# A Mamba, attention and mixture-of-experts layer: first loads on two queues, fills by SP, shared block copies, the last row's mask on PE, rows split five and three, norm steps a beat each

**Trace summary.** The page is one execution under the profiler, slowest core; times in us unless marked ns, Lnnn a source line. Parts: engine busy times, 40 slices in busy tenths (PEclk is TensorE's granted clock), DMA queues, the critical chain, the costliest instruction groups (busy, mean ns, idle before and its releaser), DMA issues. The chain is left out here.

```text
span 1012.6 us, 18279 instructions
## 1 busy us (share of the span) xinstructions
PE 773.1 (76%) x5398; PEld 519.5 (51%) x5398; DVE 641.9 (63%) x1553; ACT 487.9 (48%) x1006; POOL 459.2 (45%) x595
## 2 busy tenths in 40 slices
PE   5879788887265365988899898999778887898720
PEld 3656565665243233444445454545325886898620
DVE  3788888987234473777767776858542564456653
ACT  3565555463145002656555555645635453454553
POOL 1333323333231011234553535444657788887773
PEclk9998988899677555999988999979968999999755
DMA  1000000000166531223442433220142222224422
GB/s 41 20 22 27 6 26 27 27 11 17 42 199 204 156 116 45 68 70 93 122 120 85 115 93 97 73 77 23 37 133 68 62 69 65 63 67 139 137 74 59
DMA packets 96846, 75.76 MB, mean 75 GB/s; under 512 B 15687, under 2 KB 87731, under 8 KB 96750
## 3 DMA queue, kind: packets, MB, share of 16 engines
q1 hardware_dynamic: 90990, 62.83, 22.6%
q0 software_dynamic: 5760, 11.77, 3.4%
HBM read 44.49 MB, written 25.25 MB: 69 GB/s over the span
## 5 line engine op out<-in xcount | busy, mean ns | idle before, releaser
L1618 ACT ACTIVATE pb<-psB 128x512 f32<-128x512 f32 (+1 forms) x352 | 191.9, 559 | 230.3 <-PE psB L2040 213.0
L1721 DVE TENSOR_REDUCE mx<-psB 128x1 f32<-128x384 f32 (+3 forms) x352 | 208.4, 634 | 91.7 <-PE psB L2022 82.2
L1570 POOL TENSOR_SCALAR_AFFINE_SELECT pb<-pb 128x512 f32<-128x512 f32 x128 | 81.1, 638 | 179.4 <-ACT pb L1618 177.2
L2020 PE MATMUL psB<-kx,qx 72*128 72x384 bf16 (+3 forms) x512 | 145.5, 335 | 21.4 <-DMA kx<-k_parts 19.6
L2040 PE MATMUL psB<-qx,kx 75*128 75x256 bf16 (+3 forms) x512 | 133.4, 322 | 33.5 <-DMA qx<-mparts 29.3
L2125 PE MATMUL psB<-hT_e,w1t 128*128 128x128 f32 x624 | 89.1, 288 | 30.0 <-ACT hT_e L1648 23.2
L2022 PE MATMUL psB<-hide,ident 128*128 128x128 bf16 x512 | 109.1, 238 | 0.0
L2055 PE MATMUL psB<-pb,vx 128*32 128x512 f32 (+3 forms) x1024 | 105.1, 487 | 2.8 <-POOL pb L1570 2.8
L2040 PEld LDWEIGHTS psB<-qx,kx 75*128 75x128 bf16 x512 | 46.1, 103 | 108.7 <-ACT pb L1618 52.4
L2125 PEld LDWEIGHTS psB<-hT_e,w1t 128*128 128x128 f32 x624 | 79.8, 200 | 34.7 <-ACT hT_e L1648 26.0
L2143 PE MATMUL psB<-w2s,gT 128*128 x624 | 88.2, 288 | 1.6 <-ACT gT L1653 1.6
(11 more groups left out here) (238 smaller groups left out, 1401.6 us busy)
## 6 DMA issues: line engine op xcount, KB each, us to landing
qx<-q_parts SPq DMA_DIRECT2D x96, 96.0 KB
kx<-k_parts SPq DMA_DIRECT2D x96, 96.0 KB
hin<-slots SPq DMA_DIRECT2D x78, 65.0 KB
ys<-results SPq DMA_DIRECT2D x16, 256.0 KB
q_parts<-qpart SPq DMA_DIRECT2D x8, 384.0 KB
k_parts<-kpart SPq DMA_DIRECT2D x8, 384.0 KB
xin<-in_L_attn_X SPq DMA_DIRECT2D x8, 256.0 KB
x_rows<-x1o SPq DMA_DIRECT2D x8, 256.0 KB
```

The costliest lines, as they stand in the source:

```text
L1570: nc.gpsimd.affine_select(out=pb[step % PBUF][:, :, 0:P], in_=pb[step % PBUF][:, :, 0:P], compare_op=ALU.is_ge, fill=0.0, base=0, pattern= ...
L1618: nc.scalar.activation(pb[step % PBUF][:, h0:h0 + heads, 0:width], src, ACT.Exp).then_inc(exp_ready, 2 if u == NEXP - 1 else 1)
L1721: nc.vector.tensor_reduce(mx[:, h0:h0 + heads, qt], ps[:, S_BANK + u % banks, 0:heads * width].rearrange("p (h n) -> p h n", n=width), AX. ...
L2020: nc.tensor.matmul(out, qx[q][0:QK_ROWS, h0 + j, qt * P:(qt + 1) * P], kx[q][0:QK_ROWS, h0 + j, 0:width], start=True, stop=False)
```

**Starting point.**

- median of 3 runs: 1005.32 us
- lowest, highest: 998.30, 1010.81 us
- profiled execution: 1014.31 us
- its span in the trace: 1012.6 us
- mean granted PE clock: 0.864
- busy share PE, PEld: 76%, 51%
- DVE, ACT, POOL: 63%, 48%, 45%

**Computes.**

```python
def _L0_attn_ref(X, ...):                     # Mamba2 block, D_INNER 256, D_STATE 64, 4 heads of 64
    zxbcdt = X @ W_in.T
    z, xBC, dt = jnp.split(zxbcdt, ...)
    dt = softplus(dt + dt_bias); xBC = silu(conv(xBC) + conv_b)
    ...
    h = h * dA_t + dBx_t; y = einsum(h, C_t)  # the scan over 512 positions
    ...
    return y_normed @ W_out.T + X
def _L0_ffn_ref(x, ...):
    q, k, v = split(x @ w_qkv)                # 16 heads of 8
    attn = softmax(where(causal, q @ k.T / sqrt(8), min))
    h = layernorm(x + (attn @ v) @ w_o, g1, b1)
    probs = softmax(h @ wg); topv, topi = top_k(probs, 2)     # 8 experts, 2 of them per token
    w = topv / topv.sum() at topi
    h1 = gelu(h @ w1[e] + bb1[e]); y = h1 @ w2[e] + bb2[e]    # 128 -> 512 -> 128
    return layernorm(h + sum_e w[e] * y[e], g2, b2)
x = _layernorm(x + _L0_attn_ref(x, ...))      # called x1 below
x = _layernorm(x + _L0_ffn_ref(x, ...))
```

**Modification.** Nothing of what is computed changes. The parts are:

1. *x1b* is computed in the Mamba stage by POOL (`shift`, from x1 in SBUF, behind the step `xw_step(row, 2)` of the next row) and stored by SP there; the projection stage has neither, and its loads wait for PE's transposition alone.
2. *First loads.* SP issues row 0's twelve q transfers; ACT issues row 0's twelve k transfers and row 1's 24, ahead of its first wait.
3. *Fills* are direct transfers of SP, which reads the address of a fill with a `value_load`. Those of the first part stand ahead of the loads of w1 in row 7, those of the second part in beats 29 to 36.
4. *Block copies.* Even tiles' copies stay with POOL, odd ones go to DVE, behind its bias and result of the beat. A fifth early beat is added in slot 39 of row 7, since an odd tile is copied a beat after its offset is read.
5. *Last row.* In row 7 PE adds the mask itself (one more product of `hide` with the identity for each head of a unit), POOL does no `affine_select`, and `pv` waits for the exponents.
6. *Split.* Rows 0 to 4 make the first part (47 tiles), rows 5 to 7 the second (31). The plan stays in row 7.
7. *Norms.* Each step has a beat of its own (15 beats); "moments" becomes "stats" and "close", ACT's norms are done in halves a beat apart; a norm starts each 4.5 beats.

```diff
--- before.py
+++ after.py
...
+            def store_x1b(b):
+                sp.wait_ge(x1b_ready, b + 1)
+                sp.dma_start(x1b_rows[b], x1b[b % 2][:, :, :]).then_inc(x1b_used[b % 2], 16)
...
+                if not first:
+                    store_x1b(it * 2 + p - 1)
...
+            def shift(b):
+                if b == 0:
+                    pool.wait_ge(b2_loaded, 16)
+                pool.wait_ge(x1_ready, b + 1)
+                if b >= 2:
+                    pool.wait_ge(x1b_used[b % 2], 16 * (b // 2))
+                nc.gpsimd.tensor_tensor(x1b[b % 2][:, :, :], x1[b % 2][:, :, :], b2b[:, :].unsqueeze(1).broadcast_to([P, TILES, D]),
+                                        ALU.add).then_inc(x1b_ready, 1)
...
                 xw_step(row, 2)
+                if not first:
+                    shift(it * 2 + p - 1)
...
-SPLIT = 6
+SPLIT = 5
...
-                sp.wait_ge(shifted, row(1, 1))
-                sp.dma_start(x1b_rows[it * 2 + p], x1b[p][:, :, :]).then_inc(shift_stored[p], 16)
...
-            for it in range(0, BATCH // 2):
+            for it in range(0, BATCH // 2 - 1):
                 for p in range(2):
-                    pool.wait_ge(x_loaded[p], (it + 1) * 16)
-                    if it:
-                        pool.wait_ge(shift_stored[p], it * 16)
-                    nc.gpsimd.tensor_tensor(x1b[p][:, :, :], x1[p][:, :, :], b2b[:, :].unsqueeze(1).broadcast_to([P, TILES, D]),
-                                            ALU.add).then_inc(shifted, 1)
-                    if it < BATCH // 2 - 1:
-                        pool.wait_ge(xT_ps, Row(it, p)(1, 1))
-                        pool.wait_ge(shifted, Row(it, p)(1, 1))
-                        load(pool, it, p + 2)
+                    pool.wait_ge(xT_ps, Row(it, p)(1, 1))
...
-PLAN_ROW = SPLIT + 1
+PLAN_ROW = BATCH - 1
 PLAN_AT = [6 + i // 2 for i in range(PLAN)]
-FILL_AT = [10 + 3 * e for e in range(E)]
-FIRST_BEAT = -4
-EARLY_BEATS = {40: -4, 41: -3, 42: -2, 43: -1}
+FIRST_BEAT = -5
...
-NORM_AT = [FIRST_TILE[1] + 5 + 7 * b // 2 for b in range(SPLIT)] + [JOBS + 4 + i for i in range(BATCH - SPLIT)]
-NORM_STEPS = {"sum 1": 0, "sum 2": 1, "moments 1": 2, "rstd 1": 2, "shift 1": 3, "norm 1": 3, "gain 2": 4, "residual 2": 5,
-              "moments 2": 6, "rstd 2": 6, "shift 2": 7, "norm 2": 7, "store": 9}
+NORM_AT = [FIRST_TILE[1] + 6 + 9 * b // 2 for b in range(SPLIT)] + [JOBS + 4 + i for i in range(BATCH - SPLIT)]
+NORM_STEPS = {"sum 1": 0, "sum 2": 1, "stats 1": 2, "close 1": 3, "rstd 1": 3, "shift 1": 4, "norm 1a": 5, "norm 1b": 6, "gain 2": 7,
+              "residual 2": 8, "stats 2": 9, "close 2": 10, "rstd 2": 10, "shift 2": 11, "norm 2a": 12, "norm 2b": 13, "store": 14}
...
+        def load_q(eng, it, p, g, s):
+            q, heads, at = p % 2, slice(4 * g, 4 * g + 4), s * PARTS * DH
+            eng.dma_start(qx[q][at:at + PARTS * DH, heads, :],
+                          q_parts[it * 2 + p].rearrange("j (d h) n -> (j d) h n", d=DH)[:, heads, :]).then_inc(qk_loaded[q][g], 16)
+
+        def load_k(eng, it, p, g, s):
+            q, heads, at = p % 2, slice(4 * g, 4 * g + 4), s * PARTS * DH
+            k = k_parts[it * 2 + p, s].rearrange("(d h) n -> d h n", d=DH)[:, heads, :]
+            eng.dma_start(kx[q][at:at + PARTS * DH, heads, :], repeated(k, PARTS)).then_inc(qk_loaded[q][g], 16)
...
+        def copy_w1(eng, engine, j, at):
+
+            if j < 2:
+                eng.wait_ge(w1_loaded, E * 16)
+            wait(eng, up_ps, j - 3)
+            engine.tensor_copy(w1t[j % 4][:, :], w1s[:, bass.ds(at, F)]).then_inc(w1_ready[j % 2], 1)
...
-                load_group(sp, 0, 0, g)
+                for s in range(PARTS):
+                    load_q(sp, 0, 0, g, s)
...
-            for g in range(GROUPS):
-                load_group(sp, 0, 1, g)
...
+            def fill(g, e):
+
+                if e == 0:
+                    sp.wait_ge(planned[g], 2)
+                    if g == 0:
+                        sp.wait_ge(dead_filled, 32)
+                at = sp.value_load(fill_idx[g][0:1, e:e + 1], min_val=0, max_val=SLOTS - P)
+                sp.dma_start(slots[bass.ds(at, P), :], filler[:, :]).then_inc(filled[g], 16)
...
             sp.wait_ge(e_ps, (BATCH - 1) * NEXP)
+            for e in range(E):
+                fill(0, e)
             sp.wait_ge(s_ps, (BATCH - 1) * NMAX)
             for e in range(E):
...
-            def fill(g, e):
-
-                if e == 0:
-                    wait_apart(pool, planned[g], 2, pool_passed)
-                nc.gpsimd.indirect_dma_start(out=slots, out_offset=bass.IndirectOffsetOnAxis(ap=fill_idx[g][:, e:e + 1], axis=0),
-                                             in_=filler[:, :], in_offset=None, bounds_check=SLOTS - 1,
-                                             oob_is_err=False).then_inc(filled[g], 16)
...
-                        if h0 + heads == 4:
+                        if h0 + heads == 4 and not last:
...
-                        if n == FIRST_BEAT:
-                            find_w1(0)
-                            copy_w1(0)
-                            find_w1(1)
-                        if 0 < n + 4 < JOBS:
-                            copy_w1(n + 4)
-                        if 0 < n + 5 < JOBS:
-                            find_w1(n + 5)
+                        if n % 2 == 0 and 0 <= n + 4 < JOBS:
+                            copy_w1(pool, nc.gpsimd, n + 4, at_w1[n + 4])
+                        if n % 2 == 1 and 0 <= n + 5 < JOBS:
...
+            for g in range(GROUPS):
+                for s in range(PARTS):
+                    load_k(act, 0, 0, g, s)
+            for g in range(GROUPS):
+                load_group(act, 0, 1, g)
...
+                        if n % 2 == 1 and 0 <= n + 4 < JOBS:
+                            copy_w1(dve, nc.vector, n + 4, at_w1[n + 4])
+                        if n % 2 == 0 and 0 <= n + 5 < JOBS:
+                            at_w1[n + 5] = find_w1(dve, n + 5)
...
+                covered = it * 2 + p == BATCH - 1
                 for j in range(heads):
-                    ins = nc.tensor.matmul(ps[:, E_BANK + u % E_BANKS, j * width:(j + 1) * width],
-                                           kx[q][0:MAX_ROWS, 4 * g + h0 + j, kt * P:(kt + 1) * P],
-                                           qx[q][0:MAX_ROWS, 4 * g + h0 + j, kt * P:SEQ], start=True, stop=True)
+                    out = ps[:, E_BANK + u % E_BANKS, j * width:(j + 1) * width]
+                    ins = nc.tensor.matmul(out, kx[q][0:MAX_ROWS, 4 * g + h0 + j, kt * P:(kt + 1) * P],
+                                           qx[q][0:MAX_ROWS, 4 * g + h0 + j, kt * P:SEQ], start=True, stop=not covered)
+                    if covered:
+                        ins = nc.tensor.matmul(out[:, 0:P], hide[:, :], ident16[:, :], start=False, stop=True)
                 ins.then_inc(e_ps, 1)
...
-                pe.wait_ge(masked, row(STEPS, step + 1))
+                if it * 2 + p == BATCH - 1:
+                    pe.wait_ge(exp_ready, exps_done(row, LAST_UNIT[step]))
+                else:
...
```

114 lines of the change are left out of this document (59 added, 55 removed).

**After the run.** The edit saved 4.3% of the run time.

The changed kernel takes 961.91 us (median of 4 runs, 958.11 to 974.12) against 1003.73 us for the kernel before (998.30 to 1010.81, 4 runs): a ratio of 0.957, 95% interval 0.949 to 0.965. The run of 974.12 us was a slow one and is left out of the ratio. Predicted were 967 us, with a range of 946 to 988. Its profiled execution has a span of 959.8 us, 52.8 less than the one before.

A forecast was written before the change was run, and what follows sets the result against it. Each stretch had its own limit: PE's waits for x_b and split parts, GpSimd in middle beats, ScalarE's norm parts later. Terms summed to -38.5 us from 1014.31, 966.8 at the median; forecast 967, range 946 to 988.

The forecast's parts named there:

- x1b: Projection: without POOL's add and its wait for stores, rows come at 4.9 us; net -9 us (-13 to -5).
- The charge of 1.6 for the eighth add: End of the Mamba stage: the last row's add and store find no idle gap to hide in, +1.6 us.
- First loads: Start of attention: split parts have SP's queue to themselves, so PE waits less; net -11 us (-15 to 0).
- Rival A: Start of attention: row 1's transfers still pass before the split parts, which gain nothing; 978 us, chance 0.13.
- The last row: Row 7: mask on PE and fills on SP, waits saved against added hide products; net -1 us (-10 to +5).
- D: Row 7: masks on PE cost more than they free, 7.7 us in place of 4; 973 us, chance 0.10.
- Tiles 0 to 22: First expert beats: odd block copies come from VectorE while POOL waits for the last row's norm; -2.5 us (-5 to 0).
- Tiles 22 to 39: Middle expert beats: scatter beats of 2.8 us, others at PE's 1.90, 37.5 us in all; -12 us (-14 to -9).
- Copies on VectorE: Expert beats: a copy takes between 0.62 and 1.6 us, hidden in VectorE's idle time; +1 us (0 to +8).
- B: Expert beats: copies stretch VectorE's beats, +61 us to 1028, or 997 with half of it; chance 0.08.
- Norms and end: Late beats: spread steps give 2.6 us a beat, -4 us (-10 to +4); end 0 (-6 to +6).
- C: Late beats: norms wait as before, -0.5 in place of -4, third row in the end costs 6; 976 us, chance 0.11.

The follow-up runs named there:

- e1: Changed kernel with x1b back in the projection stage (POOL's add, SP's store): projection rows 0 to 7 44.6 us against 29.5, span 987.7 against 959.8.
- e2: Changed kernel with all first loads on SP in the old order, row 1's ahead of the split parts: first score product to first exponent unit 44.0 us against 34.1.
- e3: Changed kernel with row 0's 24 loads all on SP and only row 1's 24 on ScalarE: span 979.5 us against 959.8.
- e8: Changed kernel with k and q rows ordered by feature then part, so a k transfer's slowest dimension is 8, not 3: span 949.9 us against 959.8.
- e4: Changed kernel with the last row's mask on POOL again: row 7 takes 51.7 us against 49.7, span 959.4 against 959.8.
- e5: Changed kernel with the sixteen fills back on POOL: tiles 22 to 39 take 44.0 us against 37.7, row 7 50.3 against 49.7.
- e11: Changed kernel with the last row's mask and the fills both back on POOL: row 7 takes 57.0 us against 49.7, span 970.9 against 959.8.
- e7: Changed kernel with every block copy on VectorE: tiles 0 to 22 54.5 us against 58.8, span 955.0 against 959.8.
- e10: Changed kernel with the old steps of a norm, at the new density and split: tile 39 to the end 147.9 us against 131.2, span 982.5.
- e9: Changed kernel with rows 0 to 5 as first part and a norm each 3.5 beats: tile 39 to the end 128.6 us against 131.2, span 972.8.
- e12: Changed kernel with e7's and e8's edits, one plan step a slot and four next-row score units ahead of each row's first exponent unit: 940.06 us, 0.935 of before.

**Why the prediction was right, and where its steps were not.**

The sum came out by mechanisms that were right in the main and by errors of size that nearly cancelled; the second is luck. Of the signs named for being right, ScalarE's row 7 came at 310.27 (near 317), the first exponent unit at 365.04 (near 371), and POOL lost its fills; beats 28 to 39 take 2.08 us each and not 1.9.

*x1b: about -19 for -9, outside its bounds of -13 and -5.* The mechanism is shown by e1. The table gives it -15.4, but the kernel before, e1, e2 and the changed kernel are the four combinations of old and new x1b with old and new first loads: from row 0 in the projection to the first exponent unit they take 110.1, 102.9, 90.4 and 84.3 us. So x1b is worth 18.6 to 19.7, a part of it at the first score product, and the loads 6.1 to 7.1. The rows left are 29.53 / 7 = 4.22 us apart; I held that they could not be faster than the two rows that ran without the wait (4.68) and took 4.9. But those rows too ran beside POOL's adds and the stores of x1b; that these slowed them is likely and was not tried. The charge of 1.6 for the eighth add does not show at the start of the projection (280.7 and 280.8).

*First loads: about -7 for -11, inside the bounds of -15 and 0, and half right in its reason.* I wrote that what counts is the order of issue. e3 has that order and loses 15.2 us, since the sum had nothing for row 1's transfers delaying row 0's. What counts is which transfers are ahead in the transfer engines: row 0's k before row 1's, and e8 shows that the shape of the transfers makes them slow. Rival A (split parts behind row 1's transfers) was true in part: PE follows the end of their issues by 5.1 us, against 1.6 for the last row.

*The last row: -6.1 for -1, inside the bounds of -10 and +5.* I kept the whole slow stretch and charged the 36 hide products there, and the slow stretch got shorter instead: the row's mean clock is 0.86 against 0.76 before. e4, e5 and e11 put some 5 to 7 us on the mask and the fills together and nothing clear of the spread on each alone, which my sum, with a term for each, could not hold. D falls: the row is not longer.

*Tiles 0 to 22: +4.9 for -2.5, the wrong sign.* The step that failed is "odd copies now come from VectorE" as a gain: the even ones still stand behind row 7's layernorm, and PE waits 3.21 us for one of them. At equal clock the stretch is 1.5 longer than before, and e7 gives 0.9 of that back; the other 3.4 are falls of PE's clock, for which the sum had no term and which differ between profiles of equal beats.

*Tiles 22 to 39: -12.4 for -12.* The beat counts of POOL were right, and e5 shows that half of it (6.3) is the fills; the copies are 1.6, where 0.31 for each of eight scatter beats would make 2.5. Undone one by one the two make 7.9 of the 12.4; the rest no run tells.

*Copies on VectorE: the bounds missed.* I bounded a copy by 0.62 from below, POOL's own. It takes 0.42 when nothing holds it up. The Trainium skill, "SBUF — State Buffer", section "Who interferes with whom", lets copies of VectorE and instructions of POOL lock each other out; the 1.12 against 2.96 of the earlier trace rows agrees, and so do the four copies of 0.62 to 2.15 us. But with 39 more copies on VectorE (e7) no stretch of beats got longer, so here it changes no time that shows. B falls.

*Norms and end: -4.8 for -3 with the copies, by two errors that cancel.* The beats from tile 39 to the last went from 92.8 to 83.9 us, -8.9 for -4 and +1; the end went from 43.2 to 47.2, +4.0 for 0. The steps are worth 16.7 in e10, far more than the 4 that I took; the split is worth nothing (e9). The third row behind the last tile, for which I charged 4, is not what made the end longer, since e9, with two, has 48.8; what did is open. C falls in its own terms (PE's waits went from 13.3 to 0.8 us).

*What no term held.* 8.5 of the 52.8 us are rows 0 to 6. They lie inside the spread of twelve profiles and are not shown to be the change's; the profiled execution of before lay 9.0 above the median that I started from. Without them the sum of the stretches is -44.3, against -38.5 predicted and -41.8 in the medians. The forecast came out because terms that were too small (x1b, last row, late beats) and terms that were too good (first loads, tiles 0 to 22, the end) nearly cancelled.

**What to carry to other kernels.**

Ahead of a second queue, ask in which order the transfers of both meet in the shared transfer engines, and whether the shape of a transfer lets it use many of them: two queues without an order between them lost 15 us here, the shape gained 7.6. Where two engines' work is moved off a busy third, undo the moves one at a time and together, since what matters is the wait they make jointly. A difference in a stretch, touched by the change or not, should be compared over several profiles before it is given to the change: ten profiles of equal beats differ by 3.4 us in tiles 0 to 22, by PE's clock alone.

**What the runs showed of the hardware that was not expected.**

A copy of 128x512 floats takes 0.42 us on VectorE in most cases and 0.60 to 0.65 on POOL; beside an instruction of POOL four of 39 took 0.62 to 2.15 on VectorE. An idle time of PE of only 1.5 us is followed in some rows, and not in others of the same execution, by a granted clock of 0.50 for 16 us, which costs 6 us; with four small score units in that place (e12) no such fall stands at the start of rows 1 to 6 of the one profile. The same bytes in a transfer whose slowest dimension is 8 and not 3 arrive 5 us earlier, with the transfer engines' share at 0.61 instead of 0.40.
